# A feed-forward layer's tail on one Trainium2 core: a ring of 24 places for fetched rows, four rows combined a job, and seven row scatters issued earlier

## Chip, cores and metric

One core of one Trainium2 chip runs the whole program in one launch. The metric is the device time in microseconds of an execution. Every time below comes from runs of the kernel before or from one profiled execution of it.

## What is computed

The input x holds 32 sequences of 256 tokens with 128 channels: 8192 rows of 128. The reference applies three residual layers, a mixture of experts, a retention, and the same mixture of experts again:

```python
x = x + 0.5 * ffn(layernorm(x))
x = x + attn(layernorm(x))
x = x + 0.5 * ffn(layernorm(x))

# ffn, per row: a shared expert, and two of eight routed ones
shared = gelu(xf @ Wfc_s + bfc_s) @ Wproj_s + bproj_s
probs = softmax(xf @ Wr)
topk_p, topk_i = top_k(probs, 2)
gate = topk_p / sum(topk_p)
routed = sum over the two experts e: gate_e * (gelu(xf @ Wfc[e] + bfc[e]) @ Wproj[e] + bproj[e])
return shared + routed
```

The attention is a retention with 16 heads, a decay mask, a division by the sum of absolute scores, a root mean square per head and a gate.

## The kernel before, in words

All of x stays in SBUF as 64 blocks of 128 rows (`x[P, BLOCKS, P]`). The order of the work is written out by hand, one list of instructions per engine, with semaphores between them.

A mixture-of-experts layer is 56 *jobs* of 512 rows: 16 shared ones, and 40 routed ones in two *shares* of the rows. In layer 2 (`layer == 1` in the code) the first share covers 36 blocks and has 22 jobs, the second covers 28 blocks and has 18 jobs. `SHARED_FIRST[1] = 4` puts the jobs of layer 2 in this order: 4 shared jobs, 22 routed jobs of the first share, 18 of the second, 12 shared jobs (i = 0 to 55). Jobs are pipelined: while TensorE computes the up projection of job i, it transposes the input of job i+1 (`turn`), transposes the output of job i-2 back (`back`) and computes the down projection of job i-1 (`down`), in that order and in one queue.

Rows reach a routed job by a **scatter**: GpSimd issues one indirect DMA for each (block, choice) pair, 128 rows each, from SBUF into `x_slots` in HBM (`scatter_rows`, line 1099). The first share has 72 such DMAs, the second 56. SyncE then loads a job's 512 rows (`load_job`, line 314) once *all* scatters of its share have landed. Results go back the same way: ScalarE copies a job's output to `y_rows` and stores it to `y_slots` (`take_rows`, line 662; it waits for the store of the job before). When all jobs of a share are stored, GpSimd **gathers** one (block, choice) after another into a ring in SBUF (`pool_gather`, line 1145), and VectorE **combines** each with its gate into x (`combine`, line 1011). The ring has `G_RING = 8` places, so gather k waits until row set k-8 is combined:

```python
pool.wait_ge(y_stored, 16 * sum(SHARE_JOBS[:q + 1]))
if k >= G_RING:
    pool.wait_ge(combined, k - G_RING + 1)
pool.indirect_dma_start(ring[:, k % G_RING, :], None, ...)
```

In layer 2 VectorE combines five row sets of the first share a job from i = 30 on, four of the second share a job from i = 47 on, and what remains behind the last job (`in_jobs`, line 1900; 72 and 56 row sets in all). VectorE does its work per job in this order: `split_x` of the next job (L1026), the residual update of a shared job (L1045), two casts of the hidden values (L1034) with a subtraction each (L1036), routing steps where there are any, and the combines (L1018).

While the retention runs, layer 2's first 28 sequences are already normalised and routed beside it, and GpSimd issues its first 48 scatters of the first share between its own retention steps. At the retention's end GpSimd runs `refine_root(30)`, `apply_gates(31)` and `refine_root(31)` (lines 1764 to 1779), four small steps a refinement, all in the chain that ends the retention. Then `late_rest` (line 1114) follows: `row_scale` (a reciprocal root for the rows of tile 14; lines 1069 to 1078), 8 scatters, `row_scale` for tile 15, 16 scatters, and one power for the gates (L1129).

The normalised rows of blocks 0 to 31 lie in `xn_early`. Blocks 0 to 15 are the rows of the four shared jobs that open layer 2.

Of the kernel before, what the change touches and what calls it, by code (L numbers as in the profile page):

```python
# [58 lines left out]
BESIDE = (HALF_TILES, TILES - 2)  # L59
RESTORED = (14, 15, 8, 9, 10, 11, 12, 13)  # L60
LATE_SEQS, LATE_BY = 28, 4
LATE_COUNT, LATE_PLACE, LATE_SCATTER = 23, 24, 26
LATE_SHARES = (0, 3, 6, 8)
LATE_STEPS = {**{(22, p): 2 for p in range(7)}, (23, 6): 1, (24, 3): 1, (24, 6): 2, (24, 7): 4, (25, 0): 4, (25, 1): 4,
# [58 lines left out]
def ffn_programs(nc, m):  # L123
# [89 lines left out]
    scattered, gathered, combined = [sem(f"scattered{i}") for i in range(2)], m["gathered"], sem("combined")  # L213
    STATS = 2 * SUB
# [32 lines left out]
    def gathers(layer, half):  # L247

        first = sum(COLUMNS[:2 * layer + half])
        return range(first, first + COLUMNS[2 * layer + half])  # L250

    def share_of(k):

        return next((q, k - gathers(q // 2, q % 2)[0]) for q in range(4) if k in gathers(q // 2, q % 2))

# [755 lines left out]
    def combine(dve, k):  # L1011

        n, choice = block_and_choice(k)
        dve.wait_ge(gathered[k % G_RING], 16 * (k // G_RING + 1))
        dve.wait_ge(x_updated, counted_here["updates"])
        if choice:
            dve.wait_ge(combined, k)
        dve.scalar_tensor_tensor(x[:, n, :], ring[:, k % G_RING, :], gate[:, choice, n:n + 1], x[:, n, :],  # L1018
                                 ALU.mult, ALU.add).then_inc(combined, 1)
        counted_here["combined"] = k + 1  # L1020
# [93 lines left out]
    def late_rest(pool):  # L1114

        at = LATE_SHARES[-1] * (SEQS - LATE_SCATTER)
        for t in range(BESIDE[1], TILES):
            row_scale(pool, 1, t)
            scatter_rows(pool, 2, range(at, at + 8) if t < TILES - 1 else range(at + 8, COLUMNS[2]))
        pool_gaps(pool, 2)  # L1120

# [23 lines left out]
    def pool_gather(pool, k):  # L1145

        q, at = share_of(k)
        pool.wait_ge(y_stored, 16 * sum(SHARE_JOBS[:q + 1]))
        if k >= G_RING:
            pool.wait_ge(combined, k - G_RING + 1)  # L1150
        pool.indirect_dma_start(ring[:, k % G_RING, :], None, m["y_slot_rows"][q % 2][0:SHARE_JOBS[q] * JOB, :], slots_of(q, at))\  # L1151
            .then_inc(gathered[k % G_RING], 16)
# [8 lines left out]
            "vector_resume": vector_resume, "late_rest": late_rest}  # L1161


def retention_programs(nc, m, late):
# [584 lines left out]
    def gpsimd(pool, meanwhile):  # L1749
# [54 lines left out]
        refine_root(seqs - 2)  # L1804
        apply_gates(seqs - 1, 1)
        refine_root(seqs - 1)

# [4 lines left out]
def build(nc, x, const, mask, decay, w_qk, b_qk, w_vg, b_vg, w_o, b_o, wfc_s, wproj_s, wr, wfc, wproj, biases,  # L1812
          x_slots, y_slots, up_rows, qk_copies, out):
    ctx = ExitStack()
    with ctx:
# [12 lines left out]
        def placed(prefix, start):  # L1828
# [13 lines left out]
            "y_stored": sem("y_stored"), "gathered": [sem(f"gathered{i}") for i in range(G_RING)],  # L1842
            "x": sb("x", [P, BLOCKS, P]),
# [55 lines left out]
        def _(dve):  # L1899
            def in_jobs(layer):  # L1900
                first_gather = SHARED_FIRST[layer] + SHARE_JOBS[2 * layer] + 4
                last_gather = SHARED_FIRST[layer] + JOBS + 3

                def meanwhile(i):
                    if i == first_gather:
                        ffn["vector_gates"](dve, 2 * layer)
                        ffn["vector_gates"](dve, 2 * layer + 1)
                    for k in spread(gathers(layer, 0), i, first_gather, 4 + layer):
                        ffn["combine"](dve, k)
                    if layer == 1:  # L1910
                        for k in spread(gathers(1, 1), i, last_gather, 4):
                            ffn["combine"](dve, k)
                            remaining.remove(k)

                return meanwhile
# [118 lines left out]
```

## Time and profile before

| what | value |
|---|---|
| median of 3 runs | 1444.86 us (1444.82 to 1448.54) |
| the profiled execution | 1442.79 us, of which the span of the core is 1441.0 us |
| mean granted clock of TensorE | 0.966 |
| busy share of the span: TensorE, VectorE, ScalarE, GpSimd | 90%, 77%, 70%, 54% |
| retention ends (last update of x by VectorE) | 1010.70 us |
| layer 2's 56 jobs | 1011 to 1417 us |
| from the last job's update to the end of the span | 1417 to 1441 us |

The busy shares are means over three layers with different limits. Layer 2 has to be read stretch by stretch: its start, its routed jobs with and without combines, and its end.

### The profile page before, as it was taken

The numbers are of one execution on the slowest core, as the hardware profiler recorded it, in microseconds if no ns is written. First come the engines' busy times: TensorE is split into PE (matmuls) and PEld (weight loads), VectorE is DVE, ScalarE is ACT, GpSimd is POOL, SyncE is SP. The second block draws the span as 40 slices with busy tenths as digits, with TensorE's granted clock in tenths as the row PEclk, the third lists the DMA queues.
The fourth block names the chain that finished last, engine by engine and source line by source line (L and its number), as shares of the span: only waits on it lengthen the run. The fifth ranks groups of instructions, "written<-read, shape, count | busy, mean of one in ns | idle before, by whom it ended". The sixth has DMA issues, their size and how long they took to land.

```text
span 1441.0 us, 31353 instructions
## 1 busy us (share of the span) xinstructions
PE 1292.9 (90%) x10776; PEld 1023.5 (71%) x10776; DVE 1103.4 (77%) x2382; ACT 1011.9 (70%) x1894; POOL 782.8 (54%) x854
## 2 busy tenths in 40 slices
PE   5599899999997599999999988997799999999992
PEld 5487678888786467777777766675577878777882
DVE  7767786666887589989988888875477666778894
ACT  1476478888886287777787766686578888878651
POOL 2577228852666345655632322786815870577586
PEclk9999999999999599999999999999889999999996
DMA  9714347766674454554443433450246765676222
GB/s 282 229 47 163 137 129 223 215 188 197 195 214 145 156 164 136 165 165 135 164 147 121 147 118 97 164 181 31 73 125 186 225 195 171 193 205 193 75 78 71
DMA packets 206045, 225.06 MB, mean 156 GB/s; under 512 B 17856, under 2 KB 160576, under 8 KB 205888
## 3 DMA queue, kind: packets, MB, share of 16 engines
q1 hardware_dynamic: 147264, 168.51, 37.8%
q0 software_dynamic: 16384, 33.59, 7.7%
q10 hardware_dynamic: 42240, 20.98, 4.9%
q8 instruction: 86, 1.41, 0.4%
q14 instruction: 71, 0.58, 0.1%
HBM read 132.29 MB, written 90.72 MB: 155 GB/s over the span
## 4 chain that ended last, share of the span: by engine, by line
PE 30%; DVE 12%; issue 9%; ACT 5%; DMA 5%; POOL 3%; ACTq 0%; DVEq 0%; POOLq 0%; SPq 0%
PE psum L1325 5%; PE psum L1360 5%; PE psum L1345 5%; DMA ring<-y_slots,slot 3%; DVE ret_masked L1652 2%; PE psum L1400 2%; ACT ffn_h L643 2%; DVE ffn_h_hi L1034 2%; POOL x_slots L1111 2%; PE psum L500 1%; PE psum L1296 1%; DMA y_slots<-ffn_y_rows 1%; PE psum L502 1%; PE psum L501 1%; PE psum L519 1%
## 5 line engine op out<-in xcount | busy, mean ns | idle before, releaser
L1151 POOL DMA_INDIRECT ring<-y_slots,slot x256 | 289.6, 1131 | 198.2 <-DMA y_slots<-ffn_y_rows 99.9
L1036 DVE TENSOR_TENSOR ffn_h_lo<-ffn_h,ffn_h_hi 128x1024 fp32r<-128x1024 f32 x224 | 274.5, 1226 | 7.8
L643 ACT ACTIVATE ffn_h<-psum,ffn_w_up 128x512 f32<-128x512 f32 (+1 forms) x384 | 214.6, 615 | 15.9 <-PE psum L502 11.1
L1111 POOL DMA_INDIRECT x_slots<-ffn_xn_late,slot x120 | 150.3, 1252 | 133.0 <-DVE slot L933 97.0
L1026 DVE TENSOR_TENSOR ffn_x_lo<-psum,ffn_x_hi 128x512 fp32r<-128x512 f32 x112 | 77.3, 690 | 171.8 <-ACT ffn_x_hi L618 171.7
L1499 ACT ACTIVATE ret_absed<-ret_masked 128x1536 f32<-128x1536 f32 x128 | 189.8, 1482 | 1.5 <-PE psum L1360 0.4
L1493 ACT ACTIVATE ret_masked<-psum 128x256 f32<-128x256 f32 x256 | 98.2, 383 | 120.3 <-DVE ret_masked L1652 119.4
L1652 DVE TENSOR_TENSOR ret_masked<-psum,ret_mask 128x512 f32<-128x512 f32 x256 | 172.7, 675 | 10.7 <-PE psum L1325 10.6
L1111 POOL DMA_INDIRECT x_slots<-xn_early,slot x128 | 139.5, 1090 | 43.5 <-issue 36.6
L1034 DVE CAST ffn_h_hi<-ffn_h 128x1024 fp32r<-128x1024 f32 x224 | 155.4, 694 | 4.4 <-PE psum L521 4.1
L500 PE MATMUL psum<-ffn_x_hi,ffn_w_up 128*128 128x512 f32 (+1 forms) x384 | 141.0, 367 | 17.2 <-DVE ffn_x_lo L1026 15.1
L519 PE MATMUL psum<-ffn_h_hi,ffn_w_down 128*128 128x512 f32 (+1 forms) x384 | 142.9, 372 | 0.8 <-issue 0.8
L1325 PE MATMUL psum<-ret_qk 32*128 32x128 f32 (+1 forms) x1024 | 128.8, 331 | 10.2 <-ACT ret_masked L1493 9.6
L501 PE MATMUL psum<-ffn_x_lo,ffn_w_up 128*128 128x512 f32 (+1 forms) x384 | 137.6, 358 | 0.0
L502 PE MATMUL psum<-ffn_x_hi,ffn_w_up 128*128 128x512 f32 (+1 forms) x384 | 137.5, 358 | 0.0
L521 PE MATMUL psum<-ffn_h_hi,ffn_w_down 128*128 128x512 f32 (+1 forms) x384 | 136.5, 356 | 0.0
L520 PE MATMUL psum<-ffn_h_lo,ffn_w_down 128*128 128x512 f32 (+1 forms) x384 | 136.1, 354 | 0.0
L1018 DVE SCALAR_TENSOR_TENSOR x<-ring,gate,x 128x128 f32<-128x128 f32 x256 | 88.7, 362 | 40.1 <-DMA ring<-y_slots,slot 25.5
L1325 PEld LDWEIGHTS psum<-ret_qk 32*128 32x128 f32 x1024 | 77.3, 187 | 57.4 <-issue 24.4
L1345 PE MATMUL psum<-ret_masked,ret_v 128*32 128x256 f32 (+1 forms) x2048 | 103.3, 331 | 3.5 <-DVE logits_late L966 3.4
L1360 PE MATMUL psum<-ret_absed,ret_pick 128*32 128x256 f32 (+1 forms) x2048 | 104.3, 333 | 0.2 <-ACT ret_absed L1499 0.2
L500 PEld LDWEIGHTS psum<-ffn_x_hi,ffn_w_up 128*128 128x128 f32 x384 | 72.6, 189 | 40.4 <-DVE ffn_x_lo L1026 26.9
(211 smaller groups left out, 3046.9 us busy)
## 6 DMA issues: line engine op xcount, KB each, us to landing
ffn_w_up<-up_rows SPq DMA_DIRECT2D x96, 514.0 KB
qk_copies<-ret_parts SPq DMA_DIRECT2D x128, 256.0 KB
ret_qk<-qk_copies SPq DMA_DIRECT2D x32, 1024.0 KB, 5.4
ffn_xj<-x_slots SPq DMA_DIRECT2D x80, 256.0 KB, 4.4
y_slots<-ffn_y_rows ACTq DMA_DIRECT2D x80, 256.0 KB
x_slots<-ffn_y_rows SPq DMA_DIRECT2D x42, 256.0 KB, 4.0
up_rows<-ffn_w_down SPq DMA_DIRECT2D x8, 512.0 KB, 4.3
ring<-y_slots,slot POOLq DMA_INDIRECT x256, 3.2
```

Of the source, the lines that this page charges most:

```text
L500: pe.matmul(bank, hi, x_hi[:, cols], start=True, stop=False)
L519: pe.matmul(y_ps[:, cols], hi, a_hi, start=(c == 0 and cols.start == 0), stop=False)
L643: last = act.activation(to[:, cols], up_ps[c % UP_RING][:, cols], ACT.Gelu_apprx_tanh, bias=added[:, c:c + 1])
L1034: dve.tensor_copy(h_hi[s][:], buf[:]).then_inc(hi_done, 1)
L1036: dve.tensor_tensor(h_lo[s][:], buf[:], h_hi[s][:].bitcast(F32), ALU.subtract).then_inc(lo_done, 1)
L1111: pool.indirect_dma_start(m["x_slot_rows"][half], slots_of(q, k), share_rows(n) if q == 2 else xn_rows(n), None)\
L1151: pool.indirect_dma_start(ring[:, k % G_RING, :], None, m["y_slot_rows"][q % 2][0:SHARE_JOBS[q] * JOB, :], slots_of(q, at))\
L1325: last = pe.matmul(out, k, q, start=True, stop=True)
L1345: last = pe.matmul(r_ps[rows, base + j * P:base + SEQ], values, src, start=(i == 0 and j == 0), stop=(i == 1 and j == 1))
L1360: last = pe.matmul(a_ps[rows, j * P:SEQ], one, absed[r % A_RING][:, quarter, cols], start=(r == 0 and j == 0), stop=(r == QUADS - 1 and j ...
L1499: act.activation(absed[q % A_RING][:], masked[q][:], ACT.Abs).then_inc(abs_done, 1)
L1652: dve.tensor_tensor(masked[p // 2][:, heads, 0:2 * P], s_ps[:, p % 2, :, P:3 * P], mask[:].unsqueeze(1).to_broadcast([P, 2, 2 * P]), ALU.m ...
```

## The change

Three edits. (1) In layer 2 the fetched rows go round 24 places, the ring's 8 and blocks 0 to 15 of `xn_early`, with a semaphore for each place; a gather waits for the row set 24 before it, and the first 8 wait for what the ring held before. (2) VectorE combines four row sets of the first share a job instead of five, from i = 30 to 47; the second share starts at i = 48 instead of 47, so that 24 row sets remain behind the last job instead of 20. (3) Of the 24 scatters behind the retention, four are issued between `refine_root(30)` and `apply_gates(31)`, three behind `refine_root(31)` and ahead of the first `row_scale`, three between the two `row_scale`s, and 14 behind them. Layer 1 is unchanged.

```diff
+DEAD_ROWS = SUB * SHARED_FIRST[1]
+LATE_RING = G_RING + DEAD_ROWS
+LAST_SCATTERS = (4, 3, 3)
...
+    def in_ring(k):
+
+        at = k - gathers(1, 0)[0]
+        if at < 0:
+            return ring[:, k % G_RING, :], gathered[k % G_RING], k // G_RING
+        place = at % LATE_RING
+        row = ring[:, place, :] if place < G_RING else xn_rows(place - G_RING)
+        return row, gathered_late[place], at // LATE_RING
...
     def combine(dve, k):
 
         n, choice = block_and_choice(k)
-        dve.wait_ge(gathered[k % G_RING], 16 * (k // G_RING + 1))
+        row, landed, lap = in_ring(k)
+        dve.wait_ge(landed, 16 * (lap + 1))
         dve.wait_ge(x_updated, counted_here["updates"])
         if choice:
             dve.wait_ge(combined, k)
-        dve.scalar_tensor_tensor(x[:, n, :], ring[:, k % G_RING, :], gate[:, choice, n:n + 1], x[:, n, :],
+        dve.scalar_tensor_tensor(x[:, n, :], row, gate[:, choice, n:n + 1], x[:, n, :],
                                  ALU.mult, ALU.add).then_inc(combined, 1)
...
     def late_rest(pool):
 
-        at = LATE_SHARES[-1] * (SEQS - LATE_SCATTER)
-        for t in range(BESIDE[1], TILES):
-            row_scale(pool, 1, t)
-            scatter_rows(pool, 2, range(at, at + 8) if t < TILES - 1 else range(at + 8, COLUMNS[2]))
+        row_scale(pool, 1, BESIDE[1])
+        last_scatter(pool, 2)
+        row_scale(pool, 1, BESIDE[1] + 1)
+        scatter_rows(pool, 2, range(last_from(3), COLUMNS[2]))
         pool_gaps(pool, 2)
...
+    def last_scatter(pool, part):
+        scatter_rows(pool, 2, range(last_from(part), last_from(part + 1)))
...
-        if k >= G_RING:
+        row, landed, lap = in_ring(k)
+        late = k - gathers(1, 0)[0]
+        if G_RING <= k and late < G_RING:
             pool.wait_ge(combined, k - G_RING + 1)
-        pool.indirect_dma_start(ring[:, k % G_RING, :], None, m["y_slot_rows"][q % 2][0:SHARE_JOBS[q] * JOB, :], slots_of(q, at))\
-            .then_inc(gathered[k % G_RING], 16)
+        elif late >= LATE_RING:
+            pool.wait_ge(combined, k - LATE_RING + 1)
+        pool.indirect_dma_start(row, None, m["y_slot_rows"][q % 2][0:SHARE_JOBS[q] * JOB, :], slots_of(q, at)).then_inc(landed, 16)
...
         refine_root(seqs - 2)
+        late["last_scatter"](pool, 0)
         apply_gates(seqs - 1, 1)
         refine_root(seqs - 1)
+        late["last_scatter"](pool, 1)
...
-                last_gather = SHARED_FIRST[layer] + JOBS + 3
+                last_gather = SHARED_FIRST[layer] + JOBS + 4
...
-                    for k in spread(gathers(layer, 0), i, first_gather, 4 + layer):
+                    for k in spread(gathers(layer, 0), i, first_gather, 4):
```

GpSimd's queue at the end of the retention, before: two refinements with `apply_gates` (the row on `ret_r_sb`) between them, then `late_rest` (`veps` and `rstd` are one `row_scale`; `x_slots<-` is a run of scatters).

```order
379 L1779 TENSOR_TENSOR ret_ssum<-ret_inverse,ret_root 128x32
380 L1768 TENSOR_TENSOR ret_r_sb_118<-ret_r_sb_118,ret_gates_110 128x512
381 L1773 TENSOR_TENSOR ret_inverse<-ret_ssum,ret_root 128x32
...
384 L1779 TENSOR_TENSOR ret_ssum<-ret_inverse,ret_root 128x32
385 L1074 TENSOR_TENSOR veps<-mv,eps 128x4
386 L1078 TENSOR_TENSOR rstd<-veps,half_neg 128x4
387 L1111 DMA x_slots<-xn_early,slot 11264x128 x8
388 L1074 TENSOR_TENSOR veps<-mv,eps 128x4
389 L1078 TENSOR_TENSOR rstd<-veps,half_neg 128x4
390 L1111 DMA x_slots<-xn_early,slot 11264x128 x8
391 L1111 DMA x_slots<-ring,slot 11264x128 x8
392 L1129 TENSOR_TENSOR egap<-euler,gap 128x36
```

The same place with the change:

```order
379 L1803 TENSOR_TENSOR ret_ssum<-ret_inverse,ret_root 128x32
380 L1125 DMA x_slots<-xn_early,slot 11264x128 x4
381 L1792 TENSOR_TENSOR ret_r_sb_118<-ret_r_sb_118,ret_gates_110 128x512
...
385 L1803 TENSOR_TENSOR ret_ssum<-ret_inverse,ret_root 128x32
386 L1125 DMA x_slots<-xn_early,slot 11264x128 x3
387 L1088 TENSOR_TENSOR veps<-mv,eps 128x4
388 L1092 TENSOR_TENSOR rstd<-veps,half_neg 128x4
389 L1125 DMA x_slots<-xn_early,slot 11264x128 x3
390 L1088 TENSOR_TENSOR veps<-mv,eps 128x4
391 L1092 TENSOR_TENSOR rstd<-veps,half_neg 128x4
392 L1125 DMA x_slots<-xn_early,slot 11264x128 x6
393 L1125 DMA x_slots<-ring,slot 11264x128 x8
```

Seven scatters have moved ahead of the first `row_scale`, four of them ahead of the last `apply_gates`, and 14 instead of 16 stand behind the second `row_scale`.

VectorE's queue at the end of layer 2, before (the last job's hidden values, then the two last updates and the combines that remain):

```order
1807 L1034 CAST ffn_h_hi_66<-ffn_h_53 128x1024
1808 L1036 TENSOR_TENSOR ffn_h_lo_68<-ffn_h_53,ffn_h_hi_66 128x1024
1809 L1018 SCALAR_TENSOR_TENSOR x<-ring,gate,x 128x128 x4
1810 L1045 SCALAR_TENSOR_TENSOR x<-psum,x 128x512 x2
1811 L1018 SCALAR_TENSOR_TENSOR x<-ring,gate,x 128x128 x20
```

The same place with the change:

```order
1809 L1048 CAST ffn_h_hi_66<-ffn_h_53 128x1024
1810 L1050 TENSOR_TENSOR ffn_h_lo_68<-ffn_h_53,ffn_h_hi_66 128x1024
1811 L1032 SCALAR_TENSOR_TENSOR x<-ring,gate,x 128x128 x4
1812 L1059 SCALAR_TENSOR_TENSOR x<-psum,x 128x512 x2
1813 L1032 SCALAR_TENSOR_TENSOR x<-xn_early,gate,x 128x128 x16
1814 L1032 SCALAR_TENSOR_TENSOR x<-ring,gate,x 128x128 x8
```

Four combines have moved behind the last update, and 16 of the 24 that stand there read `xn_early` in place of the ring.

## Rows read from the trace of the kernel before

**Rows 1.** GpSimd in order of time: start us, us, engine, line, operation [idle before, releaser].

```profile
1001.21 1.27 POOL L1768 TENSOR_TENSOR ret_r_sb<-ret_r_sb,ret_gates 128x512 f32<-128x512 f32 x1 [5.16 <-ACT ret_r_sb L1511]
1003.34 0.25 POOL L1773 TENSOR_TENSOR ret_inverse<-ret_ssum,ret_root 128x32 f32<-128x32 f32 x1 [0.87 <-ACT ret_root L1518]
...
1004.33 0.25 POOL L1779 TENSOR_TENSOR ret_ssum<-ret_inverse,ret_root 128x32 f32<-128x32 f32 x1
1006.69 0.56 POOL L1074 TENSOR_TENSOR veps<-mv,eps 128x4 f32<-128x4 f32 x1 [2.11 <-DVE mv L731]
...
1008.57 1.06 POOL L1111 DMA_INDIRECT x_slots<-xn_early,slot  x1 [0.20 <-issue]
...
1020.03 1.03 POOL L1111 DMA_INDIRECT x_slots<-xn_early,slot  x1 [0.20 <-issue]
...
1041.80 0.96 POOL L1111 DMA_INDIRECT x_slots<-ring,slot  x1 [0.30 <-issue]
```

**Rows 2.** The chain that ended last, from the last scatter on: start us, us, what.

```profile
1041.80 2.23 DMA x_slots<-ring,slot
...
1044.09 2.90 DMA ffn_xj<-x_slots
```

**Rows 3.** TensorE in order of time: shared job 1, then the first routed job.

```profile
1021.08 0.50 PE L500 MATMUL psum<-ffn_x_hi,up_shared 128*128 128x512 f32 x1 [1.55 <-DVE ffn_x_lo L1026]
...
1021.65 0.40 PE L502 MATMUL psum<-ffn_x_hi,up_shared 128*128 128x512 f32 x1
...
1047.03 1.12 PE L484 MATMUL psum<-ident,ffn_xj 128*128 128x128 f32 x4 [8.64 <-DMA ffn_xj<-x_slots]
```

**Rows 4.** Stretches: length, busy us (PE, PEld, DVE, ACT, POOL), granted clock, DMA share, GB/s.

```profile
1038.20:1047.00 8.80, 0.19 (x1) 0.00 (x0) 0.00 (x0) 0.91 (x2) 7.86 (x5) 0.76 0.31 94
1047.00:1053.20 6.20, 6.17 (x19) 5.25 (x20) 2.79 (x4) 2.61 (x6) 1.94 (x1) 0.52 0.47 131
...
1098.30:1239.70 141.40, 138.11 (x767) 116.51 (x766) 91.65 (x105) 119.26 (x244) 79.18 (x62) 1.00 0.67 196
1239.70:1350.70 111.00, 106.21 (x568) 88.16 (x567) 92.94 (x159) 87.77 (x171) 76.13 (x67) 0.98 0.61 179
```

**Rows 5.** VectorE in order of time: the low part of the input of jobs 10, 31, 47.

```profile
1098.35 0.69 DVE L1026 TENSOR_TENSOR ffn_x_lo<-psum,ffn_x_hi 128x512 fp32r<-128x512 f32 x1 [1.58 <-ACT ffn_x_hi L618]
...
1239.72 0.69 DVE L1026 TENSOR_TENSOR ffn_x_lo<-psum,ffn_x_hi 128x512 fp32r<-128x512 f32 x1 [2.38 <-ACT ffn_x_hi L618]
...
1350.70 0.69 DVE L1026 TENSOR_TENSOR ffn_x_lo<-psum,ffn_x_hi 128x512 fp32r<-128x512 f32 x1 [1.53 <-ACT ffn_x_hi L618]
```

**Rows 6.** VectorE's combines as a group, 1239.7 to 1345: xcount | busy, mean ns | idle before.

```profile
L1018 DVE SCALAR_TENSOR_TENSOR x<-ring,gate,x 128x128 f32<-128x128 f32 x72 | 23.3, 349 | 11.0 <-DMA ring<-y_slots,slot 7.3
```

**Rows 7.** GpSimd's gathers of the first share as a group, 1246.8 to 1339.7.

```profile
L1151 POOL DMA_INDIRECT ring<-y_slots,slot x64 | 73.7, 1151 | 29.7 <-issue 14.6 <-DVE x L1018 13.2 <-DMA y_slots<-ffn_y_rows 1.8
```

**Rows 8.** GpSimd's gathers of the second share as a group, 1347.5 to 1437.

```profile
L1151 POOL DMA_INDIRECT ring<-y_slots,slot x56 | 66.5, 1188 | 30.1 <-issue 15.1 <-DMA y_slots<-ffn_y_rows 8.0 <-DVE x L1018 7.1
```

**Rows 9.** The same gathers in order of time.

```profile
1347.64 1.09 POOL L1151 DMA_INDIRECT ring<-y_slots,slot  x1 [7.96 <-DMA y_slots<-ffn_y_rows]
...
1363.21 0.95 POOL L1151 DMA_INDIRECT ring<-y_slots,slot  x1 [4.02 <-DVE x L1018]
...
1365.97 1.67 POOL L1151 DMA_INDIRECT ring<-y_slots,slot  x1 [0.30 <-issue]
...
1417.63 1.08 POOL L1151 DMA_INDIRECT ring<-y_slots,slot  x1 [2.00 <-issue]
...
1435.37 0.95 POOL L1151 DMA_INDIRECT ring<-y_slots,slot  x1 [0.30 <-issue]
```

**Rows 10.** VectorE behind the last job, in order of time.

```profile
1416.73 0.69 DVE L1045 SCALAR_TENSOR_TENSOR x<-psum,x 128x512 f32<-128x512 f32 x1 [0.90 <-PE psum L532]
...
1437.90 0.35 DVE L1018 SCALAR_TENSOR_TENSOR x<-ring,gate,x 128x128 f32<-128x128 f32 x1 [0.87 <-DMA ring<-y_slots,slot]
```

**Rows 11.** ScalarE in order of time: the wait for a job's store in job 18.

```profile
1154.17 0.60 ACT L670 ACTIVATE ffn_y_rows<-psum 128x512 f32<-128x512 f32 x1 [2.29 <-DMA y_slots<-ffn_y_rows]
```

More of the change, by code:

```diff
@@ L213, in ffn_programs @@
     scattered, gathered, combined = [sem(f"scattered{i}") for i in range(2)], m["gathered"], sem("combined")
+    gathered_late = m["gathered_late"]
     STATS = 2 * SUB
@@ L1114, in late_rest, with last_from @@
     def late_rest(pool):
-        at = LATE_SHARES[-1] * (SEQS - LATE_SCATTER)
-        for t in range(BESIDE[1], TILES):
-            row_scale(pool, 1, t)
-            scatter_rows(pool, 2, range(at, at + 8) if t < TILES - 1 else range(at + 8, COLUMNS[2]))
+        row_scale(pool, 1, BESIDE[1])
+        last_scatter(pool, 2)
+        row_scale(pool, 1, BESIDE[1] + 1)
+        scatter_rows(pool, 2, range(last_from(3), COLUMNS[2]))
         pool_gaps(pool, 2)
+    def last_from(part):
+        return LATE_SHARES[-1] * (SEQS - LATE_SCATTER) + sum(LAST_SCATTERS[:part])
+    def last_scatter(pool, part):
+        scatter_rows(pool, 2, range(last_from(part), last_from(part + 1)))
     def pool_scatter(pool, q):
@@ L1160, in ffn_programs @@
             "late_scale": late_scale,
-            "vector_resume": vector_resume, "late_rest": late_rest}
+            "vector_resume": vector_resume, "late_rest": late_rest, "last_scatter": last_scatter}
 def retention_programs(nc, m, late):
@@ L1842, in build @@
             "y_stored": sem("y_stored"), "gathered": [sem(f"gathered{i}") for i in range(G_RING)],
+            "gathered_late": [sem(f"gathered_late{i}") for i in range(LATE_RING)],
             "x": sb("x", [P, BLOCKS, P]),
```

## The prediction

> **What bounds the kernel now.** I read the page first (busy shares, chain by line), then the chain of waits in order of time for layer 2, then GpSimd, TensorE and VectorE in order of time where that chain passes through GpSimd or a gather, and last the stretches with the granted clock. Three places stand out; each time the queue that ends last is GpSimd's, though the page calls TensorE busy 90% of the span.
>
> *Start of layer 2.* GpSimd ends its last refinement at 1004.58, waits 2.11 us for VectorE's statistics, and issues its 24 scatters from 1008.57 to 1041.80 [rows 1]. The last one lands 2.23 us after its issue, the load of the first routed job takes 2.90 us [rows 2], and TensorE, which had finished the up projection of job 3, stands still for 8.64 us until 1047.03 [rows 3]. The granted clock falls during that wait (mean 0.76) and is 0.52 in the 6.2 us behind it [rows 4], that is about the lower of TensorE's two levels (1.2 GHz instead of 2.4).
>
> *Routed jobs with combines.* Without combines a routed job takes (1239.72 - 1098.35) / 21 = 6.73 us, with five combines a job (1350.70 - 1239.72) / 16 = 6.94 us [rows 5]. In the second stretch VectorE waits 7.3 us for gathers that have not landed [rows 6]. GpSimd issues 64 gathers there with 1.151 us each and hardly any wait beyond the fixed 0.30 us between two of them [rows 7]: 1.45 us a gather. Five a job are 7.25 us, so at five a job GpSimd itself falls behind, whatever the depth of the ring.
>
> *End.* From the first gather of the second share (1347.64) to the issue of the last (1435.37) pass 87.73 us [rows 9]. The last update of a job is at 1416.73, the last combine at 1437.90 [rows 10]: for 20 us VectorE does nothing but wait for gathers. GpSimd's own work there is 66.5 us [rows 8] and 55 gaps of 0.30 us, 83.0 us; the other 5.4 us are two waits, 4.02 us at 1363.21 and 2.00 us at 1417.63, less the gap that each contains [rows 9]. Both are waits for a place in the ring.
>
> **The change, part by part.**
>
> *Seven scatters earlier.* The first four go into the 5.16 us in which GpSimd waits for ScalarE ahead of the last `apply_gates` [rows 1]. A scatter takes about 1.27 us with its gap ((1020.03 - 1008.57 - 1.6) / 8 = 1.23, with a hold now and then more), four take 5.1: they just fit. Were all four held as long as the longest row shows (1.67 + 0.30), they would take 7.9 us; `apply_gates` would start 2.7 us late, but the refinement behind it waits 0.87 us for ScalarE anyway, and VectorE, which uses the result, is on its statistics until 1006.6 (the 2.11 us wait) and takes the refined sums behind them in its queue. Ends: 0 to 1 us of delay; I take 0. The next three start at 1004.6, partly in those idle 2.11 us, and hold the first `row_scale` until about 1008.6. Its result comes about 2 us later than now; only VectorE's `shift_rows` waits for it, behind the last update of x at 1010.70 and the statistics of tile 15, so this is covered too. Then: `row_scale` 1.9 us to 1010.5, three scatters to 1014.3, `row_scale` 1.6 us to 1015.9, and 13 spacings to the issue of the last scatter. Now 15 spacings take 1041.80 - 1020.03 = 21.77, 1.45 each; the 8 scatters ahead of them 1.27. With 1.45 the last issue is at 1034.8, with 1.27 at 1032.4; most of them still stand beside VectorE's casts, so I take 1034.5: **7.3 us** earlier (ends 7.0 and 9.4). The load ends 2.23 + 0.06 + 2.90 later, at 1039.7. TensorE is free from 1038.39 and waits 1.3 us instead of 8.64.
>
> *The clock.* A wait of 1.55 us at 1021.08 leaves TensorE at full level: the third matmul behind it shows 0.40 us [rows 3]. So I expect 1.3 us not to lower the clock either. The 6.2 us at 0.52 are then 3.2 us at full level: **3.0 us** (ends 0 and 3.0). The jobs behind it follow TensorE, as the next engine in the chain, so both gains carry on. The scatters of the second share start when the slots are known, on VectorE, and move along.
>
> *Four combines a job.* A job then needs 4 x 1.45 = 5.8 us of GpSimd, less than any job lasts, and 16 row sets lie ready before the first combine, since GpSimd no longer stops after eight. VectorE's 7.3 us of waiting [rows 6] should go. What is late next is TensorE and ScalarE, as in the stretch without combines: 6.73 us a job, which includes one 2.29 us wait for a store [rows 11] and not the small gate operations at i = 30; the two about cancel. 16 x 6.73 is 107.7 against 110.98, 3.3 us; a little more where the store's wait does not come again: **3.5 us** (ends 0, if the waits only hide another bound, and 7.3, all of the waiting). Jobs 45 to 47 get four combines that they had not, 4 x 0.35 = 1.4 us each; VectorE waits 1.53 us for ScalarE ahead of job 47 [rows 5], so they lie in that wait.
>
> *24 places at the end.* Both waits for a place go: 5.4 us. A gather that runs where GpSimd now waits can meet a VectorE cast and be held; the longest gather takes 1.67 us, one without a hold 0.95 [rows 9], so I give 0.5 back: **4.9 us**. The other way to this number: 55 x 1.25 = 68.8 plus two holds a job for the 10.7 jobs between 1347.64 and 1417, 21 x (0.6 to 0.72) = 12.6 to 15.1, makes 81.4 to 83.9 against 87.73: ends 3.8 and 6.3. The 24 remaining combines take 24 x 0.35 = 8.4 us and would be over at 1426: VectorE is still waiting for GpSimd, so four combines more behind the last job cost nothing.
>
> The same hold weighed against a rule: in the row a gather beside casts costs at most 0.72 us more than one without. The Trainium skill ("SBUF — State Buffer", section "A bandwidth-pool intuition that's wrong (but worth ruling out)") says that a DMA from GpSimd that takes some 620 ns alone took some 3100 ns beside a VectorE copy, because it cannot write its descriptors meanwhile. By that figure 21 holds would cost 21 x 2.5 = 52 us, the end would lie 33 us later than now, and freeing the ring would buy nothing. The trace has the same casts beside the same gathers and does not show it; I go by the row.
>
> *Sum.* 7.3 + 3.0 + 3.5 + 4.9 = 18.7 us. The profiled execution's 1442.79 (its span is 1441.0) becomes 1424.1. It stood 2.1 us below the median of the runs, so against that median, 1444.86, I forecast **1426.2 us**. About 0.3%, 4.3 us, is what a measurement of this kernel can tell from no change.
>
> **Rivals.**
>
> 1. *The clock stays down.* If 1.3 us of waiting, together with a slower transfer, still lowers the clock, 3.0 us are missing: 1429.2. For it: the mean of 0.76 over the present wait [rows 4] does not tell when in it the clock fell. Against: the full level behind 1.55 us [rows 3]. Chance 0.12.
>
> 2. *GpSimd, not the ring, sets both later stretches.* [rows 7] show hardly any wait for a place. If free gathers meet more holds, the third term is 0 and the fourth 3.8 at the lower end: 10.3 + 3.8 = 14.1, 1430.8. Against: four a job need only 5.8 us. Chance 0.15.
>
> 3. *The early gain is swallowed.* Jobs 5 to 9 carry VectorE's routing of the second share. If these steps ended at a fixed time, 10.3 us would be lost again and 8.4 remain: 1436.5. Against: VectorE idles ahead of job 4 as TensorE does, and the steps only follow its queue. Chance 0.05.
>
> 4. *Slower: the freed gathers delay the stores.* ScalarE cannot take the rows of a job before the store of the job before has landed; one such wait of 2.29 us is in the trace, beside a run of scatters at a DMA share of 0.67 [rows 4, 11]. If 24 gathers in flight did that in each of the 18 routed jobs that overlap them, it would cost 41 us: 1426.2 + 41 = 1467. It decides from 18.7 / 18 = 1.04 us a job. Against: the gathers already run back to back at a DMA share of 0.61 [rows 4, 7], and GpSimd cannot issue them faster than one in 1.25 us; new is only a burst of 16 ahead of the first combine. The Trainium skill ("DMA: Bandwidth & Descriptors", section "Issuing engines are not separate DMA queues") speaks for it: transfers issued by any engine share 16 DMA engines and interleave. The 2.29 us wait agrees with that; how often it comes decides. Chance 0.04.
>
> **How the numbers follow.** The forecast has 0.64, and its own ends reach from 1419 (9.4 + 3.0 + 7.3 + 6.3) to 1434 (7.0 + 0 + 0 + 3.8). Rivals 1 and 2 lie within. The range 1419 to 1435 leaves out rivals 3 and 4 and a tenth of the rest. Faster by over 0.3% are the forecast and rivals 1 to 3 but for what a mixture of their worst ends would leave: 0.92. Within 0.3%: 0.04. Slower: rival 4, 0.04.
>
> **What would show it.** In the changed profile the last scatter of the first share should be issued near 1034.5 with the last update of x still near 1010.7; TensorE's wait ahead of the first routed job should be under 2 us with a granted clock near 1.00 behind it; VectorE's combines during routed jobs should show next to no wait for gathers, and a job some 6.7 us; GpSimd should show only 0.30 us gaps between the 56 last gathers, with the last one issued about 83 us behind the first. It is wrong if the update of x moves by over 1 us, if a job's period does not fall, or if the last gather still comes 87 us after the first.

## The result, and the profile after

The changed kernel takes 1425.5 us in the median of 4 runs (1422.42 to 1426.96), the kernel before 1445.99 beside it; the ratio is 0.9853, with an interval from 0.9831 to 0.9876. That is 18 to 24 us, more than the 0.3% that a measurement of this kernel can tell. The profiled execution of the change took 1426.96 (span 1425.1).

The first place, GpSimd in order of time, answers to [rows 1]:

```profile
999.07 1.01 POOL L1125 DMA_INDIRECT x_slots<-xn_early,slot  x1 [0.15 <-issue]
...
1003.89 1.29 POOL L1792 TENSOR_TENSOR ret_r_sb<-ret_r_sb,ret_gates 128x512 f32<-128x512 f32 x1
1005.97 0.25 POOL L1797 TENSOR_TENSOR ret_inverse<-ret_ssum,ret_root 128x32 f32<-128x32 f32 x1 [0.79 <-ACT ret_root L1542]
...
1016.57 0.20 POOL L1088 TENSOR_TENSOR veps<-mv,eps 128x4 f32<-128x4 f32 x1 [0.54 <-DVE mv L744]
...
1018.09 1.03 POOL L1125 DMA_INDIRECT x_slots<-xn_early,slot  x1 [0.20 <-issue]
...
1037.27 1.01 POOL L1125 DMA_INDIRECT x_slots<-ring,slot  x1 [0.30 <-issue]
```

Four scatters end where `apply_gates` begins: it has no wait left in front, and the refinement behind it still waits 0.79 us for ScalarE (0.87 before). The last `row_scale` now waits for VectorE's statistics (0.54 us), and 14 scatters stand behind it instead of 16. The last one is issued 22.56 us behind the last update of x (1014.71); before it was 31.10 (1010.70 to 1041.80). The chain from there, and TensorE, answer to [rows 2, 3]:

```profile
1037.27 2.28 DMA x_slots<-ring,slot
...
1039.61 3.00 DMA ffn_xj<-x_slots
```

```profile
1042.66 0.66 PE L497 MATMUL psum<-ident,ffn_xj 128*128 128x128 f32 x4 [0.60 <-DMA ffn_xj<-x_slots]
```

TensorE's wait of 8.64 us is 0.60, and four transposes take 0.66 us in place of 1.12. The stretches that answer to [rows 4] (the same columns; the clock is the number before the DMA share) show a clock of 1.00 in the 6.2 us behind the wait, where it was 0.52:

```profile
1033.00:1042.60 9.60, 9.06 (x50) 7.35 (x48) 5.62 (x7) 7.63 (x14) 8.66 (x5) 1.00 0.29 88
1042.60:1048.80 6.20, 6.14 (x41) 5.61 (x42) 4.75 (x6) 4.06 (x10) 2.14 (x1) 1.00 0.42 130
```

The jobs' inputs on VectorE answer to [rows 5]: from job 31 to job 47 pass 107.38 us, 6.71 a job (110.98 before).

```profile
1091.28 0.69 DVE L1040 TENSOR_TENSOR ffn_x_lo<-psum,ffn_x_hi 128x512 fp32r<-128x512 f32 x1 [1.58 <-ACT ffn_x_hi L631]
...
1231.64 0.69 DVE L1040 TENSOR_TENSOR ffn_x_lo<-psum,ffn_x_hi 128x512 fp32r<-128x512 f32 x1 [2.83 <-ACT ffn_x_hi L631]
...
1339.02 0.69 DVE L1040 TENSOR_TENSOR ffn_x_lo<-psum,ffn_x_hi 128x512 fp32r<-128x512 f32 x1
```

In that stretch VectorE's combines have no wait for a gather left (7.3 us before, [rows 6]). The wait of job 18 for a store [rows 11] did not come again; one of 2.19 us stands in job 36, where the kernel before had one of 2.35 us (at 1276.08). VectorE's combines as groups, then ScalarE in order of time:

```profile
L1032 DVE SCALAR_TENSOR_TENSOR x<-xn_early,gate,x 128x128 f32<-128x128 f32 x40 | 13.1, 349 | 2.7
L1032 DVE SCALAR_TENSOR_TENSOR x<-ring,gate,x 128x128 f32<-128x128 f32 x24 | 7.9, 350 | 1.6
```

```profile
1267.57 0.60 ACT L683 ACTIVATE ffn_y_rows<-psum 128x512 f32<-128x512 f32 x1 [2.19 <-DMA y_slots<-ffn_y_rows]
```

At the end (GpSimd, then VectorE, for [rows 9, 10]) the last gather comes 83.87 us behind the first one of its stretch instead of 87.73, and no wait for a place stands between them (no gap is longer than 0.31 us); 17 us behind the last update VectorE still waits for gathers:

```profile
1335.56 0.96 POOL L1176 DMA_INDIRECT ring<-y_slots,slot  x1 [11.54 <-DMA y_slots<-ffn_y_rows]
...
1419.43 0.96 POOL L1176 DMA_INDIRECT ring<-y_slots,slot  x1 [0.30 <-issue]
```

```profile
1405.03 0.69 DVE L1059 SCALAR_TENSOR_TENSOR x<-psum,x 128x512 f32<-128x512 f32 x1 [0.89 <-PE psum L545]
1405.84 5.58 DVE L1032 SCALAR_TENSOR_TENSOR x<-xn_early,gate,x 128x128 f32<-128x128 f32 x15
...
1422.05 0.35 DVE L1032 SCALAR_TENSOR_TENSOR x<-ring,gate,x 128x128 f32<-128x128 f32 x1 [1.00 <-DMA ring<-y_slots,slot]
```

**Where the time went, by stretch.** The profiles of this study, cut at the same instructions (but for experiment 8, whose last jobs are slower): VectorE's `x_lo` (the low part of a job's input, as in [rows 5]) of jobs 0, 5, 31 and 47 of layer 2, and the last combine. All in us; the first column is the moment of job 0, ahead of which only seven scatters are changed.

| kernel | job 0 at | 0 to 5 | 5 to 31 | 31 to 47 | 47 to last combine | 0 to end |
|---|---|---|---|---|---|---|
| before | 1012.96 | 47.07 | 179.69 | 110.98 | 87.20 | 424.94 |
| before, another execution | 1014.39 | 46.91 | 178.50 | 114.04 | 87.11 | 426.56 |
| the change | 1016.97 | 35.96 | 178.71 | 107.38 | 83.03 | 405.08 |
| the change, another execution | 1011.49 | 36.11 | 180.72 | 107.66 | 82.86 | 407.35 |
| scatters alone | 1013.31 | 35.84 | 180.04 | 114.66 | 87.22 | 417.76 |
| 24 places and four a job alone | 1017.71 | 46.52 | 178.41 | 106.02 | 82.88 | 413.83 |
| change, five a job | 1015.96 | 35.93 | 181.24 | 107.68 | 83.01 | 407.86 |
| change, 8 places | 1015.79 | 35.95 | 178.38 | 105.72 | 91.12 | 411.17 |
| change, four scatters late | 1015.29 | 41.75 | 178.99 | 107.08 | 82.99 | 410.81 |
| 24 places, TensorE kept busy | 1016.37 | 44.20 | 179.67 | 106.63 | 82.91 | 413.41 |
| change, three jobs without copies | 1015.15 | 35.97 | 179.59 | 107.53 | 79.09 | 402.18 |

The change gains 11.1, 1.0, 3.6 and 4.2 us in the four stretches of the first pair of profiles, 19.9 in all. The moment of job 0 differs by up to 6.2 us between executions, which hides part of this in a single profile: the profiled change began layer 2 4.0 us later than the profiled kernel before.

### The profile page after: what moved, and what is told of

Its sections match the earlier page's. It is cut to its first block, busy times and chain, and to the rows that moved or that the text cites. A ratio compares the mean times of both kernels' runs of the same rounds, so it can differ in the third digit from the quotient of the medians.

```text
span 1425.1 us, 31337 instructions
## 1 busy us (share of the span) xinstructions
PE 1290.1 (91%) x10776; PEld 1021.5 (72%) x10776; DVE 1103.0 (77%) x2382; ACT 1014.0 (71%) x1894; POOL 786.8 (55%) x854
## 4 chain that ended last, share of the span: by engine, by line
PE 34%; DVE 11%; issue 8%; ACT 6%; DMA 4%; POOL 3%; ACTq 1%; DVEq 0%; POOLq 0%; SPq 0%
PE psum L1349 5%; PE psum L1384 4%; PE psum L1369 4%; DVE ret_masked L1676 2%; DMA ring<-y_slots,slot 2%; PE psum L513 2%; PE psum L1424 2%; PE psum L532 2%; PE psum L534 2%; PE psum L533 2%; PE psum L515 2%; PE psum L514 2%; ACT ffn_h L656 2%; POOL x_slots L1125 1%; DVE ffn_h_hi L1048 1%
## 5 line engine op out<-in xcount | busy, mean ns | idle before, releaser
L1176 POOL DMA_INDIRECT ring<-y_slots,slot x176 | 194.8, 1107 | 162.4 <-DMA y_slots<-ffn_y_rows 92.0
L1349 PE MATMUL psum<-ret_qk 32*128 32x128 f32 (+1 forms) x1024 | 128.2, 330 | 11.2 <-ACT ret_masked L1517 10.0
L1176 POOL DMA_INDIRECT xn_early<-y_slots,slot x80 | 97.6, 1220 | 24.4 <-issue 18.3
L672 ACT ACTIVATE ffn_xf<-psum,ffn_bias_down 128x512 f32<-128x512 f32 (+1 forms) x96 | 57.7, 618 | 63.3 <-PE psum L534 53.8
```

Source lines behind the costliest of these rows:

```text
L1176: pool.indirect_dma_start(row, None, m["y_slot_rows"][q % 2][0:SHARE_JOBS[q] * JOB, :], slots_of(q, at)).then_inc(landed, 16)
L1349: last = pe.matmul(out, k, q, start=True, stop=True)
```

## Experiments

**1. The seven scatters alone, and 2. the rest alone.** The first keeps 8 places and five combines a job:

```diff
-LATE_RING = G_RING + DEAD_ROWS
+LATE_RING = G_RING
-                last_gather = SHARED_FIRST[layer] + JOBS + 4
+                last_gather = SHARED_FIRST[layer] + JOBS + 3
-                    for k in spread(gathers(layer, 0), i, first_gather, 4):
+                    for k in spread(gathers(layer, 0), i, first_gather, 4 + layer):
```

> Only the seven scatters are moved; the ring has its 8 places and five rows are combined a job, as before the change. If the gains of the start of layer 2 are the prediction's own (7.3 us of scatters and 3.0 us of clock, carried on by TensorE to the end): 10.3 us faster than the kernel before (8.5 to 12), TensorE's wait ahead of the first routed job under 2 us, the granted clock near 1.00 behind it. If later steps swallow the early gain (rival 3): 0 to 3 us faster. The last update of x in the retention stands 0 to 1 us later against the update of its 30th sequence pair by the prediction; if the scatters are what lowered the clock earlier there, about 1.4 us later, as in the profile of the change.

The second leaves every scatter of layer 2 behind the retention:

```diff
-LAST_SCATTERS = (4, 3, 3)
+LAST_SCATTERS = (0, 0, 8)
```

> Only the 24 places and four combines a job; all 24 scatters of layer 2 at the old places. If the two halves of the change are independent, as the prediction has it: 3.5 + 4.9 = 8.4 us faster than the kernel before (range 6 to 10), TensorE's wait of some 8.6 us and the granted clock near 0.5 behind it still there. If the rings' gain needs the earlier start (nothing to overlap otherwise): under 4 us faster.

Measured: 0.9939 (0.9914 to 0.9963), 5 to 12 us faster, and 0.9936 (0.9915 to 0.9958), 6 to 12 us faster. The table shows each gain in its own stretch: 11.1 to 11.2 us from job 0 to job 5 with the scatters, and in the two last stretches 106.02 and 82.88 with the rings, as good as in the whole change. The halves are independent, and nothing later swallows the early gain (rival 3): from job 5 to job 31 all kernels take 178.4 to 181.2 us in no order. That the scatters alone took 114.66 us from job 31 to 47 is not their doing: another execution of the kernel before took 114.04 there (experiment 7). Its stretch with waits for gathers varies by some 3 us, the one without does not exceed 107.7.

**3. The change with five a job, and 4. with 8 places.** The third has the last two hunks of the first, the fourth its first hunk alone.

> The change but five combines a job, and the second share's combines from one job earlier, as before. Prediction: at five a job GpSimd itself falls behind (7.25 us a job), whatever the depth of the ring, so the 3.5 us of the middle stretch are lost: 15.2 us faster than before instead of 18.7, VectorE waits about 7 us for gathers there again. Rival: with 24 places 16 rows more lie ready ahead of the first combine, and a shortfall of 0.5 us a job for 13 jobs never uses them up, so the depth alone gives the term: as fast as the change (18.7 to 20 us faster), no such waits.

> The change but with 8 places in the ring (scatters moved, four combines a job). Prediction: the term of four a job stays (3.5 us), the 4.9 us of the end go, and the combines of the first share last 16 jobs instead of 13, so that the second share's gathers wait longer for places: 10.3 + 3.5 - 6.5 = about 7 us faster than before. Rival (the depth of the ring, not four a job, gave the middle term): 10.3 - 6.5 = about 4 us faster, and VectorE waits for gathers in the middle stretch.

Measured: 0.9847 (0.9822 to 0.9873), no different from the change, and 0.9907 (0.9883 to 0.9932), 10 to 17 us faster than before. With five a job the rival was right. VectorE's combines from 1233 to 1345 and GpSimd's gathers from 1241 to 1315 as groups, with five a job and 24 places:

```profile
L1032 DVE SCALAR_TENSOR_TENSOR x<-xn_early,gate,x 128x128 f32<-128x128 f32 x48 | 15.4, 348 | 2.8
L1032 DVE SCALAR_TENSOR_TENSOR x<-ring,gate,x 128x128 f32<-128x128 f32 x24 | 7.8, 350 | 1.2
```

```profile
L1176 POOL DMA_INDIRECT xn_early<-y_slots,slot x33 | 40.1, 1216 | 10.1 <-issue 7.9 <-DVE x L1032 1.8 <-DMA y_slots<-ffn_y_rows 0.3
L1176 POOL DMA_INDIRECT ring<-y_slots,slot x16 | 19.4, 1212 | 4.9 <-issue 3.7 <-DVE x L1032 0.9 <-DMA y_slots<-ffn_y_rows 0.3
```

GpSimd does fall behind, as predicted: (59.5 + 15.0) / 49 = 1.52 us a gather, 7.6 us for five, against 6.7 us a job. But that is 0.9 us a job, 13 us over the 15 jobs that combine, and GpSimd starts further ahead than that (its first gather, VectorE's first combines, the last gather, the last combines):

```profile
1218.07 1.03 POOL L1176 DMA_INDIRECT ring<-y_slots,slot  x1 [41.84 <-DMA y_slots<-ffn_y_rows]
...
1239.18 1.90 DVE L1032 SCALAR_TENSOR_TENSOR x<-ring,gate,x 128x128 f32<-128x128 f32 x5
...
1324.80 0.97 POOL L1176 DMA_INDIRECT xn_early<-y_slots,slot  x1 [0.30 <-issue]
...
1332.79 0.83 DVE L1032 SCALAR_TENSOR_TENSOR x<-xn_early,gate,x 128x128 f32<-128x128 f32 x2
```

The lead is 21.1 us at the first gather and still 8.0 us at the last, and no combine waits. The 24 places were not full at the start: 14 gathers had been issued when the first combine began, not the 24 that the expectation's 16 rows more make. What counts is that GpSimd did not stop. In the kernel before it stood for 10.51 us behind its eighth gather, for a place (the gather at 1246.81), and lost half of its lead there. With 8 places and four a job no combine waits either, since 4 x 1.5 is under 6.7; there GpSimd is what waits, 14.3 us for places between 1241 and 1330 (the fixed gaps of 0.30 us in these waits counted in) without harm:

```profile
L1032 DVE SCALAR_TENSOR_TENSOR x<-ring,gate,x 128x128 f32<-128x128 f32 x64 | 21.0, 348 | 4.3
```

```profile
L1176 POOL DMA_INDIRECT ring<-y_slots,slot x54 | 61.3, 1136 | 27.6 <-DVE x L1032 14.3 <-issue 11.8 <-DMA y_slots<-ffn_y_rows 1.5
```

So either half of the change alone gives the middle term, and with both the second is worth nothing there. The depth is needed at the end: with 8 places the last stretch takes 91.12 us, 8.1 more than with 24 and 3.9 more than before, since the first share's combines, four a job, last 18 jobs instead of 15. The forecast for this run, about 7 us, was too low: by the table 5.3 us came in the middle instead of 3.5, and 3.9 were lost at the end instead of 6.5.

**5. Four scatters not moved**, the rest as in the change:

```diff
-LAST_SCATTERS = (4, 3, 3)
+LAST_SCATTERS = (0, 3, 7)
```

> The change, but the four scatters ahead of the last gate product stay behind the retention (three still stand between the last refinement and the first row_scale). The first routed load should land 4 x 1.27 = 5.1 us later than with the change, TensorE's wait ahead of it be 0.6 + 5.1 = 5.7 us. If a wait of that length leaves the clock up: 5.1 us slower than the change, about 15.5 us faster than before. If it lets the clock fall as the 8.64 us of before did: up to 8.1 us slower than the change, about 12.5 us faster than before, with a granted clock near 0.5 for some 6 us behind the wait.

**6. TensorE kept busy in its wait**, on top of experiment 2:

```diff
+            if layer == 1 and i == SHARED_FIRST[1] - 1:
+                pe.wait_ge(y_taken, job["n"] - 1)
+                for _ in range(BUSY):
+                    pe.matmul(y_ps[:], up_shared[:, 0, 0:P], up_shared[:, 1, :], start=True, stop=True)
```

> The 24 places and four combines a job alone, all 24 scatters at the old places (as in the second experiment), and 35 matmuls whose result nobody reads (128x512, 0.235 us each in a row, 8.2 us) on TensorE in its wait ahead of the first routed job. If the prediction's clock term is right, that the idle wait lowers the clock and this costs 3.0 us behind it: 3 us faster than the second experiment, 11 to 12 us faster than before, granted clock 1.00 behind the wait, the load at the same time as there. If the clock falls for another reason (the slow start of layer 2): no gain over the second experiment, 8 to 9 us faster than before.

Measured: 0.9903 (0.9876 to 0.9931) and 0.9897 (0.9870 to 0.9924), both 10 to 19 us faster than before. The last 8.6, 4.8 and 8.8 us ahead of the first routed job, and the 6.2 us behind, of experiments 2, 5 and 6 (columns as in [rows 4]):

```profile
1042.80:1051.40 8.60, 0.03 (x2) 0.02 (x1) 0.00 (x0) 0.74 (x2) 7.66 (x5) 0.73 0.30 93
1051.40:1057.60 6.20, 6.20 (x20) 5.24 (x21) 2.83 (x4) 2.61 (x6) 1.96 (x1) 0.55 0.44 128
```

```profile
1040.60:1045.40 4.80, 0.04 (x1) 0.00 (x0) 0.00 (x0) 0.76 (x2) 4.78 (x2) 0.94 0.40 122
1045.40:1051.60 6.20, 6.17 (x30) 5.53 (x31) 3.49 (x5) 3.31 (x7) 2.01 (x1) 0.77 0.42 133
```

```profile
1041.50:1050.30 8.80, 8.12 (x36) 6.37 (x34) 0.00 (x0) 0.88 (x2) 7.86 (x5) 1.00 0.30 93
1050.30:1056.50 6.20, 6.20 (x42) 5.66 (x43) 4.80 (x6) 3.92 (x9) 1.93 (x1) 1.00 0.43 133
```

With the same load at the same place, idle time ahead of it gives a clock of 0.55 (close to the lower of TensorE's two levels) behind it, and 35 matmuls in its place give 1.00 and 42 matmuls in 6.2 us instead of 20. So the idle wait is what lowers the clock. Its price is read on TensorE, from the first transposes of the routed job to its first up projection, without and with the matmuls:

```profile
1051.39 1.12 PE L497 MATMUL psum<-ident,ffn_xj 128*128 128x128 f32 x4 [8.57 <-DMA ffn_xj<-x_slots]
...
1058.51 0.36 PE L513 MATMUL psum<-ffn_x_hi,ffn_w_up 128*128 128x256 f32 x1
```

```profile
1050.30 0.66 PE L498 MATMUL psum<-ident,ffn_xj 128*128 128x128 f32 x4 [0.68 <-DMA ffn_xj<-x_slots]
...
1054.84 0.37 PE L514 MATMUL psum<-ffn_x_hi,ffn_w_up 128*128 128x256 f32 x1
```

These are 7.12 and 4.54 us: **2.6 us**, not 3.0 (7.27 and 4.53, 2.7 us, between the first two profiles). Of this, 0.5 us lie in the four transposes (1.12 and 0.66 us), ahead of `x_lo` of job 4, and 2.1 us between `x_lo` of job 4 and of job 5 (11.06 and 8.94; 2.3 in the first two profiles). Over the whole run the two intervals overlap (6 to 12 and 11 to 19 us), so the price is read from the stretch. The wait of 4.8 us (5.7 expected) lies between: the clock falls shortly ahead of its end and is 0.77 on average behind it. The transposes take 1.12 us here too, and job 5 comes 9.83 us behind job 4, 0.9 later than in the change. Experiment 5's loss against the change is 4.5 us of scatters and 1.3 of clock, 5.8 in the profiles, nearer the lower of the two numbers expected; by the ratios it is 7 us, within intervals that hold both.

**7. The kernel before again**, for the retention's end: in the profile of the change the last updates of x came later by more than the shift of everything upstream.

> The kernel before again, unchanged, for one look. In its first profile the granted clock was 1.00 until about 1008.6 and the last update of x came 23.09 us behind the one three pairs earlier; in all five profiles of changed kernels, also the one that moves no scatter, the clock fell some 3 us (retention time) earlier and the distance was 24.5 us. If this differs from execution to execution whatever the kernel: either value can come here, and 24.5 settles that no change is needed for it. If the kernel before always keeps the clock longer there: 23.1 again, which would leave open that the changed code upstream does it.

VectorE's last two updates of x in the first profile of before, in this one, in the change, and in a second profile of the change (experiment 10):

```profile
1005.00 0.42 DVE L1691 TENSOR_TENSOR x<-psum,x 128x256 f32<-128x256 f32 x1 [2.00 <-PE psum L1400]
1010.70 0.42 DVE L1691 TENSOR_TENSOR x<-psum,x 128x256 f32<-128x256 f32 x1 [3.51 <-PE psum L1400]
```

```profile
1005.97 0.42 DVE L1691 TENSOR_TENSOR x<-psum,x 128x256 f32<-128x256 f32 x1 [2.91 <-PE psum L1400]
1012.13 0.42 DVE L1691 TENSOR_TENSOR x<-psum,x 128x256 f32<-128x256 f32 x1 [3.97 <-PE psum L1400]
```

```profile
1008.54 0.43 DVE L1715 TENSOR_TENSOR x<-psum,x 128x256 f32<-128x256 f32 x1 [2.91 <-PE psum L1424]
1014.71 0.43 DVE L1715 TENSOR_TENSOR x<-psum,x 128x256 f32<-128x256 f32 x1 [3.97 <-PE psum L1424]
```

```profile
1003.52 0.42 DVE L1715 TENSOR_TENSOR x<-psum,x 128x256 f32<-128x256 f32 x1 [2.00 <-PE psum L1424]
1009.23 0.42 DVE L1715 TENSOR_TENSOR x<-psum,x 128x256 f32<-128x256 f32 x1 [3.51 <-PE psum L1424]
```

The kernel before shows both waits (3.51 and 3.97 us), and so does the change. The 1.4 us belong to the execution, not to the scatters, and what the four scatters do to `apply_gates` is 0.1 us: 2.68 later than before where all upstream is 2.57 later.

**8. The last twelve jobs without copies.** Which instructions of VectorE hold GpSimd's gathers at the end?

```diff
-            dve.tensor_copy(h_hi[s][:], buf[:]).then_inc(hi_done, 1)
+            if layer == 1 and job in of_layer[1][44:]:
+                dve.tensor_tensor(h_hi[s][:], buf[:], buf[:], ALU.max).then_inc(hi_done, 1)
+            else:
+                dve.tensor_copy(h_hi[s][:], buf[:]).then_inc(hi_done, 1)
```

> The change, but in the last 12 jobs VectorE's copies of h into its high part are written as a maximum of h with itself (same values, another instruction). If the holds of GpSimd's gathers (1.55 to 1.67 us instead of 0.96) come from those copies, as the prediction took it: hardly a gather over 1.1 us left in the end stretch, the last one issued about 56 x 1.26 = 70.6 us behind the first instead of 83.9, but VectorE needs 2 x 0.54 us more a job, so that the whole comes out between 3 us faster and 5 us slower than the change. If something else holds them (the combines, the transfers): two holds a job remain and the last gather comes some 84 us behind the first.

The 56 last gathers as groups by the rows they fill, of the change and of this run, and the maximum on VectorE:

```profile
L1176 POOL DMA_INDIRECT xn_early<-y_slots,slot x32 | 40.1, 1254 | 9.8 <-issue 7.9 <-DVE x L1032 1.8
L1176 POOL DMA_INDIRECT ring<-y_slots,slot x24 | 27.9, 1164 | 18.6 <-DMA y_slots<-ffn_y_rows 11.5 <-issue 5.8 <-DVE x L1032 1.2
```

```profile
L1179 POOL DMA_INDIRECT xn_early<-y_slots,slot x32 | 31.3, 977 | 17.8 <-issue 9.1 <-DVE x L1032 8.7
L1179 POOL DMA_INDIRECT ring<-y_slots,slot x24 | 25.0, 1040 | 21.8 <-DMA y_slots<-ffn_y_rows 11.5 <-issue 5.8 <-DVE x L1032 4.5
```

```profile
L1049 DVE TENSOR_TENSOR ffn_h_hi<-ffn_h 128x1024 fp32r<-128x1024 f32 x22 | 26.8, 1216 | 0.0
```

In the change 20 of the 56 gathers take 1.5 us or more, here 2: the copies held them. In the change a held gather takes at most 0.72 us more than a free one (1.67 and 0.95), about the length of one copy (0.69). The Trainium skill ("SBUF — State Buffer", section "SBUF: two separate sides") gives a mechanism: an fp32 copy on VectorE within SBUF locks GpSimd out of the port pair they share, so that it cannot write the descriptors of its DMA. The trace agrees as far as the 20 and the 2 go; the port itself no run shows. The Trainium skill ("GPSIMD Engine Reference", section "Key points") also lists contention with VectorE instructions that have two SBUF inputs. The subtraction and the maximum are such instructions (1.2 us each, four a job), and beside them 50 of the 56 gathers stay at 0.95 to 1.07 us. Four take 1.12 or 1.13 us and two, of 1.85 and 1.98 us, are longer than any in the change; what held those two, no run tells.

The run as a whole gains nothing, 0.9872 (0.9838 to 0.9906), and the last gather comes 83.2 us behind the first, not the 70.6 expected. The maximum takes 0.53 us more than the copy, twice a job, VectorE needs 7.5 us a job, and GpSimd again waits for places (13.2 us for combines in the two groups, gaps of 0.30 us included).

**9. Three such jobs, and 10. the change beside it.** The edit of experiment 8 with another list of jobs; the tenth is the change as it is.

```diff
-            if layer == 1 and job in of_layer[1][44:]:
+            if layer == 1 and job in of_layer[1][47:50]:
```

> The change, with VectorE's copies of h written as a maximum only in jobs 47 to 49, the first three behind the start of the second share's gathers. From the run with twelve such jobs: a job of that kind takes 1.1 us longer, and its gathers lose two holds of 0.65 us. If GpSimd's gathers and VectorE's rest are the two bounds of the end: last update of a job 1405.0 + 3.3, 24 combines behind it at 0.37 end at 1417.2; last gather 1419.4 - 3.9 = 1415.5, its combine at 1418.2; so 3.8 us faster than the change (0 to 4), 24 us faster than before. If the slower VectorE just delays everything: 3 us slower than the change.

> The change itself, on the same chip as the run with three jobs, for comparison: 20.5 us faster than before, as measured first (ratio 0.983 to 0.988).

Measured: 0.9815 (0.9791 to 0.9840) and 0.9847 (0.9825 to 0.9868); medians 1422.21 and 1425.65 us, 3.4 apart. The intervals overlap, but no execution with three such jobs was slower than the fastest of the change beside it (both 1423.46 us), and the profile has the gain in its place: from job 47 to the last combine 79.09 us against 83.03 and 82.86 (last gather 78.9 us behind the first of its stretch, last update at 1407.50, last combine at 1417.33). This version is the fastest of the study, some 25 us below the kernel before.

## Why the prediction was right or wrong

The time was forecast at 1426.2 and is 1425.5, by terms of which one had the wrong cause and three a somewhat wrong size. That the two agree to 0.7 us is partly luck: the gain is 20.5 us and not 18.7, and the median of the kernel before is 1.1 us above the one the forecast started from.

- *Scatters, 7.3 us; measured 8.4* (`x_lo` of job 4 behind that of job 0: 35.86 and 27.01, less the 0.5 us of faster transposes, which belong to the clock). Of the forecast 1.3 us of waiting, 0.60 are there. The scatter behind the last `row_scale` starts 3.4 us behind the last update of x, where the prediction's times give 5.2; the 13 spacings that follow take 1.48 us each, 1.43 in the forecast. That `apply_gates` would not be late enough to matter held: 0.1 us. The prediction named a move of the last update of x by over 1 us as a sign that it is wrong. It moved by 4.0 us (1010.70 to 1014.71), but 2.57 us of that lie ahead of the first scatter moved, and experiment 7 gives the 1.4 us to the execution.
- *Clock, 3.0 us; measured 2.6 to 2.7* on TensorE. The mechanism is shown by experiment 6. The forecast scaled all of the 6.2 us by the clock; the work shrank a little less than that (from the first transposes to the eleventh matmul of the down projection, 5.99 us before and 3.26 with the change). Rival 1 did not come: 0.60 us of waiting leaves the clock at 1.00.
- *Four combines a job, 3.5 us; measured 3.6 in the first pair of profiles, 6.4 in the second.* **This step failed in its cause.** "At five a job GpSimd itself falls behind, whatever the depth of the ring" is true of the pace and false of the time: the prediction compared two rates and did not work out whether GpSimd's lead runs out within the 15 jobs. Experiment 3 shows that it does not (8.0 us are left); experiment 4 that four a job does the same without the depth. The size varies because the kernel before varies here, 110.98 and 114.04 us.
- *24 places at the end, 4.9 us; measured 4.2.* Both waits for a place went, and the gathers' own time grew from 66.5 us [rows 8] to 68.0 by holds, 1.5 where 0.5 was given. Experiment 8 shows what holds them. The prediction's 83.0 us also contain the 0.95 us of the last gather, which lie behind its issue: without them 5.7 us of waiting are left of the 87.73, of which its two waits explain 5.4.
- *Between jobs 5 and 31* the first two profiles differ by 1.0 us that no term forecast; executions of one kernel differ there by 1.2 to 2.0 us.
- *Rivals 2 to 4.* GpSimd does not set the middle stretch (rival 2): there no combine waits. The early gain is not swallowed, and the freed gathers did not delay the stores: ScalarE's waits for them over 0.7 us between jobs 5 and 47 are two of 2.3 us before, and one of 2.19 and one of 0.89 with the change.

## What to carry to other kernels

A producer slower than its consumer costs nothing while its lead lasts: multiply the shortfall by the number of steps and compare it with the lead at the first step, before a pace is called a bound. A deeper ring helps here by letting the producer keep that lead. When two edits could each remove the same wait, run each alone: here either would have done in the middle, and only one does at the end. Where GpSimd's queue ends last, look at which VectorE instructions stand beside it; a slower instruction without the hold, in a few places only, gave 3.4 us more in the medians.

## What was not expected of the hardware

At the retention's end TensorE is busy about half of the time (3.6 and 4.2 of the 8 us from 1002 to 1010 in the two profiles shown here), and its granted clock falls from 1.00 to 0.50 at a point that differs between executions. The first profile of the change and the second, whose work stands 4.1 us earlier (columns as in [rows 4]):

```profile
1004.00:1006.00 2.00, 0.63 (x4) 0.42 (x4) 1.28 (x3) 0.53 (x3) 1.21 (x2) 0.77 0.10 33
1006.00:1008.00 2.00, 1.57 (x7) 1.57 (x8) 0.00 (x0) 0.38 (x1) 1.61 (x5) 0.50 0.00 0
```

```profile
1004.00:1006.00 2.00, 0.23 (x2) 0.24 (x3) 1.68 (x9) 0.00 (x0) 1.39 (x3) 1.00 0.09 33
1006.00:1008.00 2.00, 1.31 (x8) 1.07 (x7) 0.00 (x0) 0.60 (x1) 1.90 (x3) 0.78 0.19 66
```

So the same instructions run at either level, and the last update of x comes 24.5 or 23.1 us behind the third one ahead of it, with either kernel; of the twelve profiles here ten show the longer distance. Layer 2 begins at moments 6.2 us apart in executions whose code differs up to there by at most seven scatters, a third of what the change gains: two profiles are compared by stretches, not by their ends.
